# A fused graph layer on one core: transposes run two quads ahead of the front, second layers, message, scatter and additions run further behind it

**Profiler page.** One profiled execution on the slowest core, in us unless ns is written; L12 is line 12 of the kernel. 1 busy time (PEld: TensorE's weight loads), 2 busy tenths in 40 slices (PEclk: granted clock), 3 DMA queues, 4 the chain that ended last, 5 costly groups with the idle time before them and its releaser, 6 DMA issues.

```text
span 2561.3 us, 54155 instructions
## 1 busy us (share of the span) xinstructions
PE 2035.7 (79%) x16249; PEld 1513.3 (59%) x16249; DVE 1315.4 (51%) x3512; ACT 1518.3 (59%) x3368; POOL 1479.7 (58%) x1572
## 2 busy tenths in 40 slices
PE   1468887788878888878888888887888878888887
PEld 1246665566656666556566666665556656666666
DVE  2245555555554444444444555455555555555556
ACT  1256666665665565565565666666666666656676
POOL 7456665666566666666566556556655566555530
PEclk6588888988887777887878888789987788788799
DMA  4132222222222222222222222222222222222220
GB/s 95 34 99 66 71 67 69 68 70 69 65 67 59 58 58 60 58 57 60 57 61 58 60 59 59 57 62 59 62 59 61 58 60 64 58 58 55 57 61 28
DMA packets 255905, 157.78 MB, mean 62 GB/s; under 512 B 44873, under 2 KB 226518, under 8 KB 255838
## 3 DMA queue, kind: packets, MB, share of 16 engines
q1 hardware_dynamic: 202124, 104.94, 14.1%
q0 software_dynamic: 50048, 51.35, 9.8%
q10 hardware_dynamic: 3666, 0.68, 0.2%
HBM read 146.94 MB, written 9.87 MB: 61 GB/s over the span
## 4 chain that ended last, share of the span: by engine, by line
ACT 32%; PE 30%; another core or an unknown queue 24%; issue 11%; ACTq 1%; DMA 0%; DVE 0%; DVEq 0%; SPq 0%
PE ps L609 11%; ACT xe L817 6%; ACT lg L827 6%; PE ps L571 5%; ACT lg L834 5%; PE ps L622 5%; ACT ps L846 5%; ACT lg L840 4%; ACT lg L836 3%; PE ps L626 2%; PE ps L648 2%; PE ps L561 2%; PE ps L639 2%; ACT lg L838 1%
## 5 line engine op out<-in xcount | busy, mean ns | idle before, releaser
L449 POOL DMA_INDIRECT ga<-in_x_dram,srcT x1564 | 1478.7, 945 | 987.3 <-issue 362.5
L825 ACT ACTIVATE lg<-ps,bn1c 128x512 f32<-128x512 f32 x391 | 268.6, 687 | 933.1 <-remote 672.6
L609 PE MATMUL ps<-xe,wn 64*128 64x256 f32 x1564 | 347.7, 529 | 307.0 <-ACT xe L817 295.3
L622 PE MATMUL ps<-wn,hid 128*128 128x64 f32 x3128 | 498.6, 306 | 102.7 <-issue 83.9
L1074 DVE SCALAR_TENSOR_TENSOR hid<-ps,neg_b,lg 128x512 f32<-128x512 f32 x391 | 293.0, 749 | 508.4 <-ACT lg L840 448.1
L622 PEld LDWEIGHTS ps<-wn,hid 128*128 128x128 f32 x3128 | 438.2, 215 | 146.7 <-issue 105.1
L609 PEld LDWEIGHTS ps<-xe,wn 64*128 64x128 f32 x1564 | 145.9, 228 | 383.5 <-ACT xe L817 286.7
L626 PE MATMUL ps<-we,hid 128*128 128x128 f32 x1564 | 305.7, 318 | 16.4 <-issue 14.7
L1060 DVE TENSOR_SCALAR ohT<-relb,iota_p 128x256 f32<-128x256 uint8 x391 | 137.9, 353 | 319.9 <-remote 224.8
L609 PE MATMUL ps<-ohT,bw 64*128 64x256 f32 x1564 | 301.5, 470 | 0.0
L1111 DVE TENSOR_TENSOR acc<-acc,ps 64x64 f32 x782 | 171.6, 219 | 186.6 <-issue 180.1
(11 more groups left out here) (124 smaller groups left out, 1947.9 us busy)
## 6 DMA issues: line engine op xcount, KB each, us to landing
ea<-in_edge_attr_dram SPq DMA_DIRECT2D x195, 256.0 KB
ga<-in_x_dram,srcT POOLq DMA_INDIRECT x1564
bw<-b_tab SPq DMA_DIRECT2D x782, 32.0 KB
relb<-rel_tab SPq DMA_DIRECT2D x196, 64.0 KB
b_tab<-share SPq DMA_DIRECT2D x25, 250.0 KB
out_dram<-xs SPq DMA_DIRECT2D x25, 125.0 KB
xs<-in_x_dram SPq DMA_DIRECT2D x3, 750.0 KB
rows_i<-in_dst_dram SPq DMA_DIRECT2D x1, 768.0 KB
```

What stands on the lines that cost most here:

```text
L449: pool.indirect_dma_start(to[:, t % 2, t // 2, :], None, x, bass.IndirectOffsetOnAxis(ap=idx[:, t:t + 1], axis=0)).then_inc(done, 16)
L609: pe.matmul(ps[:, 2 * (u % 2) + k, 0:PAIR], weights, rows, start=(end == 0), stop=(end == 1), skip_group_check=True)
L622: pe.matmul(hg[:, t * D:(t + 1) * D], hid[:, u % 2, t * P:(t + 1) * P], wn2[:, :], start=False, stop=False, skip_group_check=True)
L825: act.activation(lg[:, u % 2, 0:QUAD].rearrange("p (k e) -> p k e", k=2), z[:, :, 0:PAIR], ACT.Abs, bias=bn1c[:, 0:1]).then_inc(n_abs, 1)
```

**Starting point.**

| | before |
|---|---|
| median of 3 runs | 2569.56 us (2561.03 to 2576.23) |
| profiled execution | 2564.04 us, span 2561.3 us |
| PE busy | 2035.7 us, 79% of the span |
| weight loads (PEld) | 1513.3 us, 59% |
| DVE busy | 1315.4 us, 51% |
| ACT busy | 1518.3 us, 59% |
| POOL busy | 1479.7 us, 58% |
| mean granted clock of TensorE | 0.825 |
| DMA | 157.78 MB, mean 62 GB/s |

**Computes.**

```python
nodes = node_state[edges].reshape(num_edges, -1)          # x[src], x[dst]: 200000 edges, 12500 nodes, 64 wide
gates = ssp(edge_state @ We1 + be1) @ We2 + be2           # ssp(v) = softplus(v) - log 2
gates = gates * (1.0 - sigmoid(5.0 * (edges_distance - 3.5)))
h = ssp(nodes @ Wn1 + bn1) @ Wn2 + bn2
messages = h * gates
message_sum = zeros_like(node_state).at[edges[:, 1]].add(messages)
new_state = node_state + (ssp(message_sum @ Ws1 + bs1) @ Ws2 + bs2)
out = layernorm(x + new_state)                            # destinations are sorted
```

**Modification.** In step s TensorE now begins with the transposes of quad s + 2, then does the front of quad s, the scatter of quad s - 4 and the second layers of quad s - 2. ScalarE begins a step with the copy of quad s + 2, before the sizes of quad s, and presets the bank of quad s - 1 behind the logarithms. VectorE forms the message of quad s - 3, the one-hot rows of quad s - 2 and adds quad s - 4. `xe` has four places in place of two. The loops run one step longer, and the node layer waits for the additions by one step more (`BACK`).

```diff
@@ -87,7 +87,7 @@
 
     STEPS = 8
     NODE0 = 206
-    BACK = 4
+    BACK = 5
     EARLY = NG - 3
     TAIL0 = NODE0 + STEPS * EARLY
     assert NODE0 % 2 == 0 and EARLY % 2 == 0 and TAIL0 + STEPS < NQ < TAIL0 + STEPS + 3
@@ -185,7 +185,7 @@
         relb = sb("relb", [P, RING, PAIR], U8)
         ohT = sb("ohT", [P, 2, PAIR])
         oh = sb("oh", [P, RING, 4, W])
-        xe = sb("xe", [P, 2, 2, PAIR])
+        xe = sb("xe", [P, RING, 2, PAIR])
         lg = sb("lg", [P, 2, QUAD + PAIR])
         hid = sb("hid", [P, 2, QUAD + PAIR])
         gcut = sb("gcut", [P, 2, PAIR])
@@ -605,14 +605,14 @@
                 for end in range(2):
                     for k in range(2):
                         half = slice(k * D, (k + 1) * D)
-                        weights, rows = (wn1[half, 0, :], xe[half, u % 2, 1, :]) if end == 0 else (bw[half, b, :], ohT[half, u % 2, :])
+                        weights, rows = (wn1[half, 0, :], xe[half, u, 1, :]) if end == 0 else (bw[half, b, :], ohT[half, u % 2, :])
                         pe.matmul(ps[:, 2 * (u % 2) + k, 0:PAIR], weights, rows,
                                   start=(end == 0), stop=(end == 1), skip_group_check=True)
                 if node is not None:
                     node_step(q, *node)
                 if share_off is not None:
                     share_step(q, share_off)
-                gates_in(u, u % 2).then_inc(z_mm, 1)
+                gates_in(u, u).then_inc(z_mm, 1)
 
             def mid(q, u, hg):
 
@@ -670,14 +670,15 @@
                 u = v % RING
                 if known and s == 0:
                     transposes(0, 0)
+                    transposes(1, 1)
+                if not known or s + 2 < NQ:
+                    transposes(s + 2, (v + 2) % ARING)
                 if not known or s < NQ:
                     front(s, v, node, share_off)
-                if not known or s + 1 < NQ:
-                    transposes(s + 1, (v + 1) % ARING)
-                if not known or s >= 3:
-                    back(s - 3, (u - 3) % RING)
-                if not known or 1 <= s <= NQ:
-                    mid(s - 1, (u - 1) % RING, ps_hg[(u - 1) % 2])
+                if not known or s >= 4:
+                    back(s - 4, u)
+                if not known or 2 <= s <= NQ + 1:
+                    mid(s - 2, (u - 2) % RING, ps_hg[u % 2])
 
             def general_step(q, u):
                 pe.wait_ge(s_ea[u - u % 2], per_ring(q, u, RING, 16) + (16 if isinstance(q, int) and q == NQ - 1 else 0))
@@ -730,7 +731,7 @@
                 with pe.Fori(0, EARLY - 1, 2) as g:
                     for u in range(2 * STEPS):
                         fast_step(g * STEPS + (NODE0 + u), (NODE0 + u) % ARING, (g + u // STEPS, u % STEPS))
-                for s in range(TAIL0, NQ + 3):
+                for s in range(TAIL0, NQ + 4):
                     fast_step(s, s % ARING, group_at(s))
                 node_out(NG - 2)
                 pe.wait_ge(flushed, NQ)
@@ -812,9 +813,9 @@
 
             def evacuate(q, u):
                 act.wait_ge(xe_t, q + 1)
-                if reached(q, 2):
-                    act.wait_ge(z_mm, q - 1)
-                act.copy(xe[:, u % 2, :, :].rearrange("p h e -> p (h e)"), ps_xe[:, :]).then_inc(xe_e, 1)
+                if reached(q, RING):
+                    act.wait_ge(z_mm, q - (RING - 1))
+                act.copy(xe[:, u, :, :].rearrange("p h e -> p (h e)"), ps_xe[:, :]).then_inc(xe_e, 1)
 
             def sizes(q, u):
 
@@ -856,15 +857,17 @@
             def fast_step(q, u, node=None, share_off=None):
                 if isinstance(q, int) and q == 0:
                     evacuate(0, 0)
+                    evacuate(1, 1)
+                if not isinstance(q, int) or q + 2 < NQ:
+                    evacuate(q + 2, (u + 2) % RING)
                 sizes(q, u)
                 if share_off == 0:
                     share_turned(q)
                 if node is not None and node[1] == 0:
                     node_sizes(node[0])
-                if not isinstance(q, int) or q + 1 < NQ:
-                    evacuate(q + 1, (u + 1) % RING)
                 logs(q, u)
-                fill(q, ps_hg[u % 2], 2)
+                if not isinstance(q, int) or q >= 1:
+                    fill(q - 1, ps_hg[(u - 1) % 2], 2)
                 if share_off == 2:
                     share_rows(q)
                 if node is not None:
@@ -935,6 +938,7 @@
                         fast_step(g * STEPS + (NODE0 + u), (NODE0 + u) % RING, (g, u))
                 for q in range(TAIL0, NQ):
                     fast_step(q, q % RING, group_at(q))
+                fill(NQ - 1, ps_hg[(NQ - 1) % 2], 2)
                 node_square(NG - 2)
                 node_sizes(NG - 1)
                 node_log(NG - 1)
@@ -1134,16 +1138,16 @@
                     node_add(node[0])
                 if not known or 1 <= s <= NQ:
                     hidden(s - 1, (u - 1) % RING)
-                if not known or 2 <= s <= NQ + 1:
-                    message(s - 2, (u - 2) % RING, ps_hg[(u - 2) % 2])
+                if not known or 3 <= s <= NQ + 2:
+                    message(s - 3, (u - 3) % RING, ps_hg[(u - 3) % 2])
                 if node is not None:
                     node_step(*node)
                 if not known or s + 2 < NQ:
                     pick(s + 2, (u + 2) % RING)
-                if not known or 1 <= s <= NQ:
-                    one_hot(s - 1, (u - 1) % RING)
-                if not known or s >= 3:
-                    flush(s - 3, (u - 3) % RING)
+                if not known or 2 <= s <= NQ + 1:
+                    one_hot(s - 2, (u - 2) % RING)
+                if not known or s >= 4:
+                    flush(s - 4, u)
 
             ACC3 = -(-SB * P // 3)
 
@@ -1278,6 +1282,7 @@
                         fast_step(g * STEPS + (NODE0 + u), (NODE0 + u) % RING, (g, u))
                 for s in range(TAIL0, NQ + 3):
                     fast_step(s, s % RING, group_at(s))
+                fast_step(NQ + 3, (NQ + 3) % RING)
                 node_add(NG - 2)
                 node_sum(NG - 2)
                 node_hidden(NG - 1)
```

**Predicted.** It took a ring of waits through the copy of xe as the bound, then GpSimd's gathers: about 108 us, 375 quads at 5.0 us and 35 us of end, about 2020, plus 90 for lower clock and node steps: 2110 us (2015 to 2400).

**Outcome.** Run time went up by 0.73%.

| | before | after |
|---|---|---|
| median | 2573.53 us | 2590.28 us |
| ratio to before | 1 | 1.0073 (95% interval 1.0054 to 1.0092) |
| profiled span | 2561.3 us | 2587.4 us |
| mean granted clock of TensorE | 0.825 | 0.841 |

The kernel did not become 18% faster, as forecast, but 0.7% slower. Two lines of the page after: busy us, share of the span and instructions of each engine, then the chain that ended last.

What follows compares the result with a forecast made beforehand.

Steps and rivals of the forecast that it cites:

- What holds it is a ring of waits: Long loop: sizes, copy of xe, front and next sizes wait on each other, 6.2 us from sizes to sizes.
- TensorE could do a step in 4.4 us: Long loop: a step of about 6.3 us could take 4.4 us at the matmul rate seen without gathers.
- The stretch without gathers: Between 2500 and 2530 us, same steps but no gathers: 287 matmuls in 30 us, 9.6 per us at clock 1.00.
- The front's wait and most of ScalarE's wait go: Per 158 quads, the front's 119.9 us waiting for xe and most of ScalarE's 376.4 us before sizes should go.
- GpSimd's next limit is 5.0 us a quad: After the change, four gathers of 943 ns with issue time, 4.7 us, about 5.0 with the gap between quads.
- 35 us of end: Allowance of 35 us for the kernel's end, added behind 375 quads at 5.0 us.
- The rival, TensorE at work for 4.7 us while gathers run, near 2555 us: From front's start to next sizes TensorE really works, so matmuls make the 6.2 us; no gain; same 0.07.
- one step of drain: The only work the forecast counted as added by the change; slower had chance 0.05.

**Why the prediction was wrong.**

The main cause of the measured outcome: a step of this loop lasts as long as one quad's four gathers, 4.7 us, and the 1.5 to 1.7 us until TensorE's signals (its semaphore updates) have come out behind them and GpSimd has begun the next quad; the change shortens neither. With the gathers left out the changed kernel took 1742.35 us and the kernel before 1811.51, in place of 2590 and 2570. With three gathers a quad it took 2121.66 us: 375 quads with one gather of 1.25 us less are 469 us, and 468.6 were saved. In both kernels the signal of a quad's transposes comes 0.01 us after their modelled end when there are no gathers, and 1.9 us (before) and 3.2 us (after, both medians) behind that end when there are four. With gathers issued without a break, and no semaphore between them and TensorE, the changed kernel took 3734.22 us: TensorE then started one instruction every 1.40 us.

*"What holds it is a ring of waits" from the sizes through the copy of xe to the front and back.* This is the step that failed. The ring is there, and each of its waits was read rightly, but the event that started it anew was late by itself: in both kernels the transposes' signals came out about 1.3 us after the quad's fourth gather ended (median 1.25 us before, 1.33 after). Without gathers the unchanged ring lets a step of 4.2 to 4.4 us through. The forecast's own rows had a sign: two thirds of the wait before the sizes (249.9 of 376.4 us) had a releaser that the trace could not name. The same trace has another: when ScalarE's sizes start at 1526.37, VectorE starts in the same instant and GpSimd 0.29 us later, all behind a gather that ended at 1525.16.

```profile
1524.22 0.94 POOL L449 DMA_INDIRECT ga<-in_x_dram,srcT  x1 [0.30 <-issue]
...
1526.37 0.69 ACT L825 ACTIVATE lg<-ps,bn1c 128x512 f32<-128x512 f32 x1 [2.52 <-PE ps L571]
1526.37 0.35 DVE L1060 TENSOR_SCALAR ohT<-relb,iota_p 128x256 f32<-128x256 uint8 x1 [1.04 <-PE ps L571]
...
1526.66 0.94 POOL L449 DMA_INDIRECT ga<-in_x_dram,srcT  x1 [1.50 <-PE ps L563]
```

*TensorE could do a step in 4.4 us.* The product as written, 6.3 x 6.6 / 9.6, is 4.3; from unrounded numbers it is 4.4. The estimate held: without gathers a step took 4.2 to 4.4 us in the kernel before and 4.0 to 4.2 us in the changed one. The stretch without gathers was taken as a sign of what TensorE could reach with all waits hidden, but what it lacked was the gathers.

*The front's wait and most of ScalarE's wait go.* The front's wait for the copy went, from 119.9 to 0 us in 1000 us. ScalarE's wait moved from the sizes to the copy: 376.4 us before, 59.6 + 310.6 after. A wait that moves at its full size is held by something else.

*GpSimd's next limit is 5.0 us a quad.* This was mis-sized. GpSimd's pause behind each quad was taken as slack that a faster TensorE would fill. It measured 1.5 to 1.7 us before and after, since GpSimd waits there for transposes whose signal comes out only behind GpSimd's own last gather. So 375 quads cost 6.3 us each and not 5.0.

*35 us of end.* This term was mis-sized too, by less. When the last gather is done TensorE still has the ring's 16 quads to work off: 93.5 us in the kernel before and 99.4 after, from the last gather's end to the kernel's. The sum as measured in the kernel after is 112.2 us until quad 16's first gather, 2375.8 us for 375 quads and 99.4 us of end, 2587.4 us.

*The rival, TensorE at work for 4.7 us while gathers run, near 2555 us.* Its time was close, and it named the gathers; its mechanism does not hold as it stands: two gathers a quad with the same bytes gave 1790.88 us, so it is not the traffic by bytes that stretches the matmuls.

*Slower by 0.7%.* The forecast counted one step of drain. The place of the transposes and of their copy at the head of the step was the price: with the front again ahead of the transposes and the sizes ahead of the copy, and all distances as changed, the kernel took 2547.09 us, 0.9923 (0.9892 to 0.9953) of the kernel before. In the traces, the first front came at 109.0 us before, 115.1 after and 112.5 with the order undone; front 206 at 1399.3, 1433.5 and 1404.8 us; the end at 2561.3, 2587.4 and 2547.8 us. In quads 20 to 200 GpSimd's pause was 1.53, 1.71 and 1.58 us. The transposes' signal came 1.25, 1.33 and 1.25 us behind the fourth gather (medians). Why their place delays it is not shown.

What inside the chip lets gathers hold TensorE stays open. In the normal loop and in the run with unbroken gathers the signals come late while gathers run, by microseconds in the one and by some 88 us in the other, and both times they come 0.01 us after the modelled end once there are none. That both are one effect is the simplest reading; no run shows the place. The landing of the rows is not what the signals wait for: with three gathers a quad 48% of the transposes' signals came before the last packet of their gathers had ended.

**What to carry to other kernels.**

When several engines come free in the same instant and the waits have no nameable releaser, look for the event before that instant on the engine that seems to have slack, here the last indirect gather on GpSimd, before you shorten the ring of waits. Leave that engine's work out of both kernels in an experiment: it tells at once whether a reordering can be worth anything (here 69 us, once the gathers are gone). In a loop like this the number of gathers a step is the lever: two in place of four, with the same bytes, took 31% off. Whether the instructions or their packets count is open, since both were halved.

**What the runs showed of the hardware.**

While indirect gathers were issued back to back on GpSimd, TensorE started one matmul or weight load every 1.40 us (922 of 1220 intervals, 1221 starts in 1700 us, at a granted clock of 0.50), while single operations of VectorE took their usual 0.42 and 0.47 us. The transposes' signals came some 88 us after their modelled end in that stretch, and 0.01 us after it when the gathers were over. The Trainium skill (SBUF — State Buffer, SBUF: two separate sides) states that TensorE's path to SBUF never waits on another engine and that DMA and compute cannot slow each other there. These numbers do not show that SBUF is the place, but whoever concludes from that page that gathers and matmuls run side by side is refuted by this run: 3734.22 us in place of 1742.35. The gathers slowed as well, from 0.94 to 1.08 us each.
